# Openings of a macaron block: the first rows of work of a three-stage kernel reordered

**Trace summary.** How to read it: one execution, slowest core, us unless ns; L and a number is a source line. 1 busy time by engine, 2 the same in 40 slices (tenths; PEclk the granted TensorE clock), 3 DMA queues, 4 the chain that set the end, 5 groups by cost and what they waited for, 6 DMA issues and landing times.

```text
span 561.5 us, 11656 instructions
## 1 busy us (share of the span) xinstructions
PE 501.9 (89%) x3152; PEld 382.9 (68%) x3152; DVE 399.0 (71%) x1207; ACT 388.7 (69%) x772; POOL 268.1 (48%) x298
## 2 busy tenths in 40 slices
PE   1359999999999777999999999967699999999996
PEld 0247777787787565767676767645487787787784
DVE  2848888988987644566666666555688988897854
ACT  3438777877855354888888888844578877876552
POOL 2426766766766441122222122212466766776563
PEclk9988999999999886999999999977799999999999
DMA  5453561462464200000000000000662563563461
GB/s 186 118 110 82 116 150 43 112 152 56 96 152 102 52 0 1 1 2 0 0 0 0 0 1 2 1 2 2 150 147 66 119 163 72 117 152 100 94 151 37
DMA packets 25600, 40.83 MB, mean 73 GB/s; under 512 B 3288, under 2 KB 8800, under 8 KB 25568
## 3 DMA queue, kind: packets, MB, share of 16 engines
q1 hardware_dynamic: 25136, 38.69, 29.6%
q10 hardware_dynamic: 432, 1.77, 0.9%
HBM read 37.83 MB, written 2.62 MB: 72 GB/s over the span
## 4 chain that ended last, share of the span: by engine, by line
PE 83%; DVE 5%; issue 5%; ACT 4%; POOL 1%; DMA 1%; POOLq 0%; ACTq 0%; DVEq 0%
PE pG L1169 7%; PE pG L1170 6%; PE pG L1171 6%; PE pY L1169 5%; PE pY L1171 5%; PE pY L1170 5%; PE T L1340 5%; PE T L1333 5%; PE pU L1169 4%; PE pU L1170 4%; PE pU L1171 4%; PE pU L1388 3%; PE pU L1409 3%; PE pG L1374 3%; PE pC L1171 2%
## 5 line engine op out<-in xcount | busy, mean ns | idle before, releaser
L465 POOL TENSOR_TENSOR gated_lo<-gated,gated_hi 128x512 fp32r<-128x512 f32 x144 | 186.0, 1295 | 104.4 <-ACT gated_hi L539 103.0
L539 ACT ACTIVATE gated_hi<-gated 128x512 fp32r<-128x512 f32 x144 | 90.8, 631 | 82.7 <-DVE gated L937 81.6
L623 ACT ACTIVATE silu_g<-pG 128x512 f32<-128x512 f32 x128 | 75.7, 591 | 3.6 <-PE pG L1171 3.2
L1169 PE MATMUL pG<-x_hi,w_hi 128*128 (+1 forms) x144 | 66.6, 463 | 10.4 <-ACT silu_g L623 10.3
L931 DVE TENSOR_TENSOR pU<-pU,silu_g 128x512 f32<-128x512 f32 x80 | 56.0, 699 | 26.1 <-PE pU L1171 24.7
L937 DVE TENSOR_TENSOR gated<-pU,cw 128x512 f32<-128x512 f32 x80 | 55.3, 692 | 18.0 <-issue 14.0
L1169 PE MATMUL pY<-gated_hi,w_hi 128*128 128x512 f32 x144 | 57.7, 400 | 6.4 <-POOL gated_lo L465 6.4
L1170 PE MATMUL pG<-x_lo,w_hi 128*128 (+1 forms) x144 | 58.6, 407 | 0.0
L1171 PE MATMUL pG<-x_hi,w_lo 128*128 (+1 forms) x144 | 58.4, 405 | 0.0
L1171 PE MATMUL pY<-gated_hi,w_lo 128*128 128x512 f32 x144 | 57.2, 397 | 0.0
L1170 PE MATMUL pY<-gated_lo,w_hi 128*128 128x512 f32 x144 | 56.9, 395 | 0.0
(11 more groups left out here) (139 smaller groups left out, 1137.6 us busy)
## 6 DMA issues: line engine op xcount, KB each, us to landing
cw<-combine_rows SPq DMA_DIRECT2D x128, 256.0 KB, 5.7
X<-x_dram SPq DMA_DIRECT2D x8, 256.0 KB, 2.7
out_dram<-X SPq DMA_DIRECT2D x8, 256.0 KB, 2.1
exp_k<-wall_dram ACTq DMA_DIRECT2D x1, 576.0 KB, 5.0
silu_g<-wall_dram ACTq DMA_DIRECT2D x1, 576.0 KB, 6.3
gated<-wall_dram ACTq DMA_DIRECT2D x1, 576.0 KB, 7.8
combine_rows<-cwt SPq DMA_DIRECT2D x16, 32.0 KB, 1.8
wqkv_sb<-wqkv_dram SPq DMA_DIRECT2D x1, 192.0 KB, 2.8
```

The lines of the kernel that those rows point to most:

```text
L465: nc.gpsimd.tensor_tensor(gated_lo[:, j % 3], gated[:, j % 3], gated_hi[:, j % 3].bitcast(F32), ALU.subtract).then_inc(gated_lo_done, 1)
L539: return nc.scalar.activation(o, i, ACT.Copy)
L623: nc.scalar.activation(silu_g[:, (j - 1) % 4], pG[:, j % 2], ACT.Silu).then_inc(silu_done, 1)
L1169: nc.tensor.matmul(o, w_h, x_h, start=start, stop=False)
```

**Timings so far.**

| what | before |
|---|---|
| median time | 563.03 us |
| time of the profiled execution | 563.26 us |
| its span | 561.5 us |
| TensorE (PE) busy | 501.9 us, 89% |
| VectorE (DVE) busy | 399.0 us, 71% |
| ScalarE (ACT) busy | 388.7 us, 69% |
| GpSimd (POOL) busy | 268.1 us, 48% |
| chain that ended last | PE 83%, DVE 5%, issue 5%, ACT 4% |
| mean granted TensorE clock | 0.957 of full speed |

**Task.**

```python
x = x + 0.5 * ffn(layernorm(x), ...)
x = x + attn(layernorm(x), ...)
x = x + 0.5 * ffn(layernorm(x), ...)      # the same weights as the first

def ffn(x):                                # x: 4096 x 128
    scores = sigmoid(x @ gate_kernel)      # 16 experts, 4 groups of 4
    s = scores + gate_bias
    # the 2 groups with the greatest sum of their top 2, then the top 4 experts in them,
    # weights normalised to sum 1, times 2.5 -> combine (n x 16)
    inter = silu(x @ w_gate[e]) * (x @ w_up[e])          # each expert: 128 -> 64
    y = sum_e combine[:, e] * (inter @ w_down[e])
    return y + (silu(x @ sw_gate) * (x @ sw_up)) @ sw_down

def attn(x):                               # 16 heads of 8, 64 random features
    q, k, v = x @ w_qkv.T
    q_, k_ = exp(q @ rf.T / 8 - |q|), exp(k @ rf.T / 8 - |k|)
    out = (q_ @ (k_.T @ v)) / (q_ @ k_.sum(0) + 1e-6)
    return out @ w_out.T + b_out
```

**Patch.** At the start of the program: ScalarE splits all three weight matrices before it copies the first chunk; VectorE makes `w_lo` of gate and up and GpSimd normalises the second chunk and makes its `x_lo`; chunk 0's logits go to a PSUM bank of their own (T1, its transpose is in T0) and wait for the copy `xt_sb` alone; chunk 1's transposes and logits come inside chunk 0's first block; `weights_copy(0)` comes ahead of the first SiLU; SyncE issues the first spread of the combine weights after x chunks 1 to 3, then x chunks 4 to 7 and the attention's loads.

At the end of attention: layer norm, transposes, split, logits and routing of the second feed-forward stage's first chunk are placed in the last two rows; their sigmoid is an exponential on ScalarE and an addition and a reciprocal on VectorE; the last row's `o_product`, transposes and projection are placed between the first products of the second stage. The hunks that only declare semaphores are left out.

```diff
@@ -348,20 +348,22 @@
             sp.dma_start(combine[:, EXPERTS:TS, :].rearrange("p e t -> p (e t)"), zeros).then_inc(combine_padded, 16)
-            for c in range(1, CHUNKS):
-                sp.wait_ge(x_loaded, 16 * c)
-                sp.dma_start(x_chunk(c), x_v[c]).then_inc(x_loaded, 16)
-            sp.dma_start(wqkv_sb[:], wqkv).then_inc(small_loaded, 16)
-            sp.dma_start(wout_sb[:], wout).then_inc(small_loaded, 16)
-            sp.dma_start(bout_rows[:], b_out.partition_broadcast(P)).then_inc(small_loaded, 16)
-            sp.wait_ge(rf_zeroed, 1)
-            for part in range(3):
-                for hh in range(HG):
-                    r = (part * HG + hh) * HD
-                    sp.dma_start(rf_raw[r:r + HD, hh * NF:(hh + 1) * NF], rft).then_inc(rf_loaded, 16)
-            sp.dma_start(rf_raw[3 * HG * HD:STACK, :], norm_sel).then_inc(rf_loaded, 16)
+            def load_x(chunks):
+                for c in chunks:
+                    sp.wait_ge(x_loaded, 16 * c)
+                    sp.dma_start(x_chunk(c), x_v[c]).then_inc(x_loaded, 16)
+            def load_attention():
+                sp.dma_start(wqkv_sb[:], wqkv).then_inc(small_loaded, 16)
+                sp.dma_start(wout_sb[:], wout).then_inc(small_loaded, 16)
+                sp.dma_start(bout_rows[:], b_out.partition_broadcast(P)).then_inc(small_loaded, 16)
+                sp.wait_ge(rf_zeroed, 1)
+                for part in range(3):
+                    for hh in range(HG):
+                        r = (part * HG + hh) * HD
+                        sp.dma_start(rf_raw[r:r + HD, hh * NF:(hh + 1) * NF], rft).then_inc(rf_loaded, 16)
+                sp.dma_start(rf_raw[3 * HG * HD:STACK, :], norm_sel).then_inc(rf_loaded, 16)
@@ -387,7 +389,11 @@
-            for f in range(CHUNKS + 1):
+            load_x(range(1, 4))
+            spread_weights(0)
+            load_x(range(4, CHUNKS))
+            load_attention()
+            for f in range(1, CHUNKS + 1):
                 spread_weights(f)
@@ -438,11 +444,10 @@
                 rstd_of(1, TILES)
-                pool.wait_ge(w_hi_ready, 2)
-                cols = slice(BLOCKS * P, 2 * BLOCKS * P)
-                nc.gpsimd.tensor_tensor(w_lo[:, cols], w_stage[1], w_hi[:, cols].bitcast(F32),
-                                        ALU.subtract).then_inc(w_lo_ready[1], 1)
+                ln_apply(1, CT, TILES)
+                pool.wait_ge(combine_ready, 1)
+                x_lo_part(1, 1)
                 nc.gpsimd.memset(rf_raw[:], 0.0).then_inc(rf_zeroed, 1)
@@ -452,13 +457,22 @@
+            def x_lo_part(f, c):
+                cols = ds(c * CT, CT)
+                pool.wait_ge(xhi_ready, f + 1)
+                nc.gpsimd.tensor_tensor(x_lo[:, cols], xt_sb[:], x_hi[:, cols].bitcast(F32),
+                                        ALU.subtract).then_inc(xlo_ready, 1)
+            def ln_apply(p, x0, n):
+                pool.wait_ge(rstd_ready, p + 1)
+                pool.wait_ge(xt_ready, p + XT_CREDIT)
+                for t in range(n):
+                    last = nc.gpsimd.tensor_scalar(xn[:, t * H:(t + 1) * H], X[:, x0 + t * H:x0 + (t + 1) * H],
+                                                   meanvar[:, t, 0:1], rstd[:, t:t + 1], ALU.subtract, ALU.mult)
+                last.then_inc(xn_ready, 1)
             def ffn(f0, ln0):
-                def x_lo_part(f, c):
-                    cols = ds(c * CT, CT)
-                    pool.wait_ge(xhi_ready, f + 1)
-                    nc.gpsimd.tensor_tensor(x_lo[:, cols], xt_sb[:], x_hi[:, cols].bitcast(F32),
-                                            ALU.subtract).then_inc(xlo_ready, 1)
                 def lo_part(n, j):
@@ -473,6 +487,8 @@
                             x_lo_part(c + f0 + 2, c + 2)
+                        if j == 2 and not prev and f0 > 0:
+                            bias(ROWS - 1)
                         if j >= 1:
@@ -511,10 +527,14 @@
                     rstd_of(a + (2 + LN_ATT), 2)
+                if last(a + 1):
+                    ln_apply(LN_FFN2, 0, TILES)
+                    rstd_of(LN_FFN2 + 1, TILES)
                 if has(a, -1):
                     bias(a - 1)
-                if last(a):
-                    rstd_of(LN_FFN2 + 1, TILES)
+                if last(a + 1):
+                    ln_apply(LN_FFN2 + 1, CT, TILES)
+                    x_lo_part(CHUNKS, 0)
@@ -523,7 +543,7 @@
             row(ROWS - 1, 1)
-            row(ROWS, 0)
+            x_lo_part(CHUNKS + 1, 1)
             ffn(CHUNKS, LN_FFN2)
@@ -564,6 +584,12 @@
                 nc.scalar.activation(scores_t[:], bank[:, 0:P], ACT.Sigmoid).then_inc(scores_ready, 1)
+            def scores_exp(f, bank):
+                act.wait_ge(logits_ready, f + 1)
+                act.wait_ge(scores_tok_ready, f)
+                nc.scalar.activation(scores_t[:], bank[:, 0:P], ACT.Exp, scale=-1.0).then_inc(scores_exp_ready, 1)
@@ -621,8 +647,12 @@
                             nc.scalar.activation(silu_g[:, (j - 1) % 4], pG[:, j % 2], ACT.Silu).then_inc(silu_done, 1)
+                        if not prev and f0 > 0:
+                            if j == 0:
+                                weights_copy(f)
+                            if j == 1:
+                                on_copy(ROWS - 1)
                         if j == 2 and not prev:
-                            weights_copy(f)
                             ln_apply(c + (ln0 + 2), (c + 2) * CT, c + shift0(f0))
@@ -723,6 +753,9 @@
                     k_features(a, 2)
+                if last(a):
+                    scores_exp(CHUNKS, T0[:])
+                if has(a, 0):
                     k_features(a, 3)
@@ -742,16 +775,20 @@
+            nc.scalar.preload_act_table_set("sigmoid_and_others")
             act.wait_ge(gate_loaded, 16)
...
             copy(gk[:, 0:EXPERTS], gk_raw[:]).then_inc(small_hi_ready, 1)
-            x_hi_part(0, 0, 0, FIRST_BANKS[0])
             weight_hi(0)
             weight_hi(1)
-            scores(0, FIRST_BANKS[0])
             weight_hi(2)
-            x_hi_part(1, 1, 1, FIRST_BANKS[1])
-            scores(1, FIRST_BANKS[1])
+            act.wait_ge(xt_ready, 1 + XT_CREDIT)
+            copy(xt_sb[:], T0[:]).then_inc(first_xt_copied, 1)
+            copy(x_hi[:, 0:CT], T0[:]).then_inc(xhi_ready, 1)
+            scores(0)
+            x_hi_part(1, 1, 1, T0[:])
+            scores(1)
+            weights_copy(0)
             ffn(0, 0)
@@ -760,12 +797,9 @@
+            x_hi_part(CHUNKS + 1, 1, LN_FFN2 + 1, T1[:])
             o_copy(ROWS - 1)
-            x_hi_part(CHUNKS, 0, LN_FFN2, FIRST_BANKS[0])
-            on_copy(ROWS - 1)
-            scores(CHUNKS, FIRST_BANKS[0])
-            x_hi_part(CHUNKS + 1, 1, LN_FFN2 + 1, FIRST_BANKS[1])
-            scores(CHUNKS + 1, FIRST_BANKS[1])
+            scores_exp(CHUNKS + 1, T1[:])
             ffn(CHUNKS, LN_FFN2)
@@ -942,7 +976,7 @@
-                                dve.wait_ge(att_x_done, ROWS)
+                                dve.wait_ge(att_x_done, 6)
                             ln_stats(c + (2 + ln0), (c + 2) * CT, TILES)
@@ -971,7 +1005,12 @@
                                 dve.wait_ge(x_loaded, c * 16 + 64)
+                            else:
+                                dve.wait_ge(att_x_done, ROWS)
                             ln_stats(c + (3 + ln0), (c + 3) * CT, TILES)
+                        if j == 0 and not prev and f0 > 0:
+                            add_projection(ROWS - 1)
                         if before_attention(c, f0):
@@ -1007,6 +1046,13 @@
+            def sigmoid(f):
+                dve.wait_ge(scores_exp_ready, f - CHUNKS + 1)
+                nc.vector.tensor_scalar(scores_t[:], scores_t[:], 1.0, None, ALU.add).then_inc(scores_den_ready, 1)
+                dve.wait_ge(scores_den_ready, f - CHUNKS + 1)
+                nc.vector.reciprocal(scores_t[:], scores_t[:]).then_inc(scores_ready, 1)
             def route(f, first, last):
@@ -1093,19 +1139,30 @@
                     norm_parts(a + 1)
+                if last(a):
+                    sigmoid(CHUNKS)
                 if has(a, -1):
...
                 if last(a):
-                    ln_apply(LN_FFN2, 0, TILES)
-                    dve.wait_ge(att_x_done, 4)
-                    ln_stats(LN_FFN2 + 1, CT, TILES)
+                    route_scores(CHUNKS, T0[:])
+                    route(CHUNKS, 0, 4)
                 if has(a, 1):
...
                     ln_apply(a + (2 + LN_ATT), (a + 2) * BT, 2)
+                elif last(a + 1):
+                    dve.wait_ge(att_x_done, 4)
+                    ln_stats(LN_FFN2 + 1, CT, TILES)
                 if has(a, -1):
                     add_projection(a - 1)
+                if last(a + 1):
+                    dve.wait_ge(xt_ready, LN_FFN2 + 1 + XT_CREDIT)
+                    dve.wait_ge(logits_ready, CHUNKS)
+                    dve.wait_ge(xlo_ready, CHUNKS)
+                    nc.vector.tensor_copy(xt_sb[:], T2[:])
+                if last(a):
```

(129 more changed lines are left out.)

**Predicted.** TensorE was taken to set the time, kept waiting at two seams: 563.0 - 8.5 (opening) - 13.4 (before the second FFN) = 541.1 us. Predicted 541 us, 8 in 10 between 536 and 548.

**After the run.** The kernel now needs 2.9% less time.

| | before | changed |
|---|---|---|
| median of 4 runs each, us | 564.69 | 546.74 (546.01 to 549.28) |
| ratio, 95% interval | | 0.9706 (0.9667 to 0.9746) |
| profiled execution: time, span, us | 563.26, 561.5 | 546.79, 545.0 |
| TensorE busy, us | 501.9 | 498.5 |
| mean granted clock | 0.957 | 0.963 |

What follows compares the result with a forecast made beforehand.

Steps and rivals of the forecast that it cites:

- TensorE sets the time, and what is shortened at the two seams shortens the kernel: Whole kernel: TensorE busy 502 of 561 us, kept waiting at the opening and before the second FFN, both on the wait chain.
- The opening, as far as the first use of the combine weights: Kernel start: x_lo near 14 us, cwt 21.2, cw usable 28.1, TensorE resuming between 30 and 33; gain 9.5 us before charges.
- The late second transfer of combine weights, charged 1 us: Opening: SyncE's x and attention loads delay the second spread to near 45 us, cwt near 41; charged 1 us, leaving 8.5.
- the lead of three blocks: Opening: products run three blocks ahead, so the second spread's lateness was charged only 1 us.
- The end of attention, 13.4 us: Before the second FFN: routing, transposes and split moved into last two rows; TensorE resumes 15.9 us earlier, 13.4 after charge.
- the clock, which the prediction had left to its range: Shorter gaps may also spare some time at the low clock; given no size, left in the range.
- The charge of 2.5 us for the fuller last rows: Last attention rows: some 6 us more VectorE and 2 us more TensorE work, partly in idle time; charged 2.5 us.
- What slower could have looked like: Routing stalls last rows, late second spread starves first FFN: over 22 us, about 570 us; slower by over 1%: 0.02.

**Why the time came out above the forecast.**

**Main cause.** The change made the kernel 17 to 18 us faster where 22 had been forecast, because the new opening kept only part of what it won. It let TensorE start the experts' products 10.7 us sooner, but SyncE issues its DMAs in the order written, and the second chunk's combine weights now stood behind four loads of x and 16 loads for attention: they were sent 7.5 us after they were ready. VectorE waited 7.3 us for them, TensorE stood for 5.4 us and then took 1.8 us more over nine products at half clock (granted clock 0.50). With the attention's loads alone moved behind that transfer the kernel took 536.95 us instead of 546.7, and with two of the x loads moved behind it as well 539.1 us; the difference between these two is within the noise. With SyncE's old order in the changed kernel (all loads first) it took 545.9 us: the wait then falls on the first chunk, so the new order as changed was worth nothing that the times show. Nearly all of what the change did gain comes from the end of attention: with the old opening put back the kernel still took 548.1 us against 563.9 before, and the 1.4 us by which the new opening beats that (ratios 0.9706 and 0.9721) four runs can't tell from nothing.

A ruler used below is the DMA that SyncE issues behind each chunk's cwt: the lead is how much sooner it comes than in the kernel before.

**TensorE sets the time, and what is shortened at the two seams shortens the kernel.** Right: the 15.3 us that the second feed-forward stage's first chunk was ahead were 16.5 us at the last chunk, and with the late transfer put right the opening's lead was 11.6 us at the first stage's last chunk (173.48 - 161.88).

**The opening, as far as the first use of the combine weights.** Right, each position within 1.2 us: x_lo was said to be ready near 14 us, and TensorE's first gate product came at 14.23; routing's end was said as 18.6 and measured as 19.5; cwt 21.2 and 22.2; cw usable 28.1 and 29.3; TensorE again at 30 to 33 and 31.5. The gain was said as 9.5 us and was 9.5 us there.

**The late second transfer of combine weights, charged 1 us: this step failed.** The prediction named the mechanism, SyncE's loads between the first and the second transfer, but mis-sized it twice. It had the second transfer start near 45 us, 4 us after its cwt, and it started at 48.54, 7.5 us after. The four x loads held the queue for 13.3 us where 10.2 (four times 2.55) had been put: the first of them, issued right behind the eight loads of cw, let the next one go only 7.5 us later, the others after 2.7 us each. They also began at 29.26 us, where cw had been said to be usable at 28.1, as cwt itself was 1.0 us late. And the lead of three blocks was taken to hide all but 1 us of 4. It hid about 2 us (7.5 us of lateness less the gap of 5.4), and 1.2 us were free in the kernel in which the transfer was issued at 42.0 us. So the term measured 7.1 us, by the ruler's third chunk with the transfer late and on time (68.16 - 61.06), where 1 had been charged; with it the prediction's sum would have come to about 547 us. The row of TensorE's gap says why the lead hid so little: TensorE waited for ScalarE's copy of the chunk before's y, and in ScalarE's order that copy stands behind the split of the first block that needs cw. TensorE's own gate and up products were three blocks ahead, but its next down product, that of the shared block, hung on cw through another engine's queue. The Trainium skill, "DMA: Bandwidth & Descriptors", section "Anatomy of one DMA — SWDGE (gpsimd) path", says that a semaphore wait happens on the issuing sequencer before dispatch. The traces agree for SyncE's queue: each x load waits there for the one before it, and everything behind it waits too.

**The end of attention, 13.4 us.** Right in mechanism and near in size: with the old opening and this part alone the kernel was 15.9 us faster by time (interval 12 to 19), and in that trace 13.2 us in the stretch from the first stage's last chunk to the second's first one and 1.3 us more after it. That last part goes with the clock, which the prediction had left to its range: from 370 to 400 us it was 0.73 in the kernel before and 1.00 in this one. The charge of 2.5 us for the fuller last rows was measured as 3.1 us. Sigmoid as an exponential, an addition and a reciprocal keeps ScalarE's table through the rows: the 1.28 us table load between on_t and scores_t of the kernel before is gone from there, and only the one before the first SiLU is left at this seam. The Trainium skill, "ScalarE: Activation LUTs", section "What ACT_TABLE_LOAD costs", gives 1283 ns for the load, which agrees, and 2.66 us with a drain, which does not, and the measurement decides: in the changed kernel's opening the SiLU starts 1.30 us after the load does (22.20 and 23.50 us), and the load 0.02 us after the copy before it ends.

**What slower could have looked like.** Routing in VectorE's queue was feared to hold up the mask of kv, and the late transfer to starve the whole first stage, by over 22 us together. The mask was late, but only by 0.9 us of TensorE's time, and one chunk was starved, not the stage: from the third chunk on the lead stays between 3.9 and 4.2 us.

**What stays open.** From the first stage's last chunk to attention's first o_product the kernels whose instructions there are the same took different times; from there to the last o_product they took the same (the kernel before has less work in its last two rows):

| kernel | last chunk to first o_product, us | mean granted clock there | first to last o_product, us |
|---|---|---|---|
| before | 55.8 | 0.82 | 141.1 |
| changed | 57.8 | 0.79 | 144.2 |
| changed, second transfer before two x loads and attention's loads | 55.3 | 0.81 | 144.3 |
| changed, second transfer before attention's loads | 53.9 | 0.87 | 144.1 |
| changed, all loads first | 56.3 | 0.82 | 144.1 |
| changed, old opening | 55.7 | 0.82 | 144.2 |

The longest goes with the lowest clock and the shortest with the highest. Why the clock differs wasn't tried, and one trace of each kernel doesn't show whether it belongs to the kernel or to the execution. It makes up to 4 us of a single trace uncertain. It took 2.0 us from the changed kernel's lead, and is a likely part of why the quickest kernel gained 9.2 us by time where its ruler shows 7.4 us at the first stage's last chunk.

**What to carry to other kernels.**

When a stage is moved forward, follow every transfer that it feeds to the engine that issues it, and list what stands before it in that queue at the new time, the next chunk's transfer too and not only the first's. Loads that nothing needs soon (attention's weights, needed over 100 us later) go behind whatever a chunk waits for. Before you count blocks of work ahead as cover for a late transfer, check that none of the engine's next instructions hangs on that transfer through another engine's queue. Measure a gain with a ruler that recurs in every chunk: it tells in one look where a lead is won and where it is lost, which the total can't.

**What the runs showed of the hardware that was not expected.**

GpSimd took three times as long as VectorE for the same normalisation of a chunk (four 128x128 subtract-and-multiply): 3.20 us in the opening and 3.15 and 3.14 us in the rows, against 1.11 us on VectorE. In the opening that cost TensorE only 1.6 us of idle time before the transposes, because it had the first gate and up products meanwhile. Nor had VectorE been quick at this place: in the kernel before it took 3.51 us for this chunk, having started 0.07 us after GpSimd's `w_lo`; the first of its four instructions took 2.94 us where its median is 0.34.

```profile
15.26 3.20 POOL L471 TENSOR_SCALAR xn<-X,meanvar,rstd 128x128 f32<-128x128 f32 x4
...
18.51 0.66 PE L1230 MATMUL T<-ident,xn 128*128 128x128 f32 x4 [1.56 <-POOL xn L471]
```

The kernel before:

```profile
17.66 2.61 POOL L444 TENSOR_TENSOR w_lo<-silu_g,w_hi 128x1152 fp32r<-128x1152 f32 x1
17.73 3.51 DVE L798 TENSOR_SCALAR xn<-X,meanvar,rstd 128x128 f32<-128x128 f32 x4 [0.75 <-POOL rstd L412]
```

Small VectorE instructions, too, sometimes end only with the GpSimd instruction beside them. In the changed kernel's last row an addition on 128x4 elements took 0.93 us, where it takes 0.17, and ended at 371.36, as GpSimd's x_lo did at 371.34:

```profile
370.07 1.27 POOL L463 TENSOR_TENSOR x_lo<-xt_sb,x_hi 128x512 fp32r<-128x512 f32 x1 [0.74 <-ACT xt_sb L559]
...
370.43 0.93 DVE L926 TENSOR_SCALAR w_sum<-w_sum 128x4 f32<-128x4 f32 x1
```
